# Drain of the convolution stage: four engines' program order redrawn, last three exponentials in one block

## The edit

The exponentials' buffers `below` and `exps` become one buffer with three places, in which the exponential is taken in place. The three exponentials of batches 5, 6 and 7 stand together on ScalarE behind `answer(0)`, and the three `weigh` calls together on VectorE behind `place(7)`. The order of the drain is redrawn on all four lists; reading batch 7's counts is moved out of `place(7)`, behind the second tile list. GpSimd's program text is the same, but its scatters of batches 5, 6 and 7 wait for the moved `weigh` calls. In the convolution loop itself only the buffer's place changes.

```diff
+ROUTED_AT_ONCE = 3
-        below = sb("below", [P, TILES, EXPERTS])
-        exps = sb("exps", [P, TILES, EXPERTS])
+        below_of = sb("below", [P, ROUTED_AT_ONCE, TILES, EXPERTS])
...
             def exps_of(b):
                 if live(b, BATCHES):
                     act.wait_ge(g0["below"], b + 1)
-                    wait(act, g0["score"], b)
-                    nc.scalar.activation(exps[:, :, :], below[:, :, :], ACT.Exp)...
+                    nc.scalar.activation(below_of[:, b % ROUTED_AT_ONCE, :, :], below_of[:, b % ROUTED_AT_ONCE, :, :], ACT.Exp)...
...
  # ScalarE
             gate_row(0)
-            exps_of(5)
             high_row(2)
+            gate_row(1)
             x1_of(6)
-            exps_of(6)
-            gate_row(1)
             high_row(3)
             gate_row(2)
             x1_of(7)
             high_row(4)
             gate_row(3)
             answer(0)
+            for b in range(5, BATCHES):
+                exps_of(b)
             high_row(5)
-            exps_of(7)
             gate_row(4)
...
  # VectorE, best_at and place
-                wait(dve, g0["exps"], b)
+                wait(dve, g0["score"], b - ROUTED_AT_ONCE + 1)
...
-                if b + 1 in PHASE_ENDS:
+                if b + 1 in PHASE_ENDS[:-1]:
                     read_counts(b)
...
  # VectorE, the drain
             choose(5)
+            scaled_product(7)
+            low_row(0)
             residual(6)
-            low_row(0)
-            scaled_product(7)
             place(5)
-            first_norm(6)
             low_row(1)
             gated_row(0)
+            first_norm(6)
             residual(7)
-            weigh(5)
             low_row(2)
+            gated_row(1)
+            first_norm(7)
             choose(6)
-            first_norm(7)
-            share_tiles(1)
-            gated_row(1)
             low_row(3)
-            list_tiles(1)
-            place(6)
             gated_row(2)
             turned_row(0)
-            first_shares()
-            weigh(6)
+            place(6)
             low_row(4)
             choose(7)
             gated_row(3)
             turned_row(1)
-            first_steps()
+            place(7)
+            weigh(5)
+            weigh(6)
+            weigh(7)
+            share_tiles(1)
             low_row(5)
-            place(7)
-            share_rest()
             gated_row(4)
             turned_row(2)
-            weigh(7)
+            list_tiles(1)
+            read_counts(7)
+            first_shares()
+            first_steps()
             low_row(6)
             gated_row(5)
             turned_row(3)
+            share_rest()
...
  # TensorE
             load_expert(0)
+            projection(7)
             row_transpose(0)
-            projection(7)
             rank_of_rows(5)
             pre_transposes(7)
             row_transpose(1)
             up_products(0)
             output(7)
-            x1_transposes(6)
             row_transpose(2)
             up_products(1)
+            x1_transposes(6)
+            row_transpose(3)
+            hidden_transposes(0)
+            up_products(2)
             gate_logits(6)
-            row_transpose(3)
-            up_products(2)
-            hidden_transposes(0)
             x1_transposes(7)
-            rank_of_rows(6)
             row_transpose(4)
+            hidden_transposes(1)
+            down_product(0)
             up_products(3)
             gate_logits(7)
-            hidden_transposes(1)
-            down_product(0)
-            row_transpose(5)
-            rank_of_rows(7)
-            up_products(4)
+            rank_of_rows(6)
             hidden_transposes(2)
             down_product(1)
+            row_transpose(5)
+            up_products(4)
+            rank_of_rows(7)
```

More of the change, by code:

```diff
@@ L714, in exps_of @@
                     act.wait_ge(g0["below"], b + 1)
-                    wait(act, g0["score"], b)
-                    nc.scalar.activation(exps[:, :, :], below[:, :, :], ACT.Exp).then_inc(g0["exps"], 1)
+                    nc.scalar.activation(below_of[:, b % ROUTED_AT_ONCE, :, :], below_of[:, b % ROUTED_AT_ONCE, :, :], ACT.Exp).then_inc(g0["exps"], 1)
             def hidden_rows(b):
@@ L1054, in best_at @@
                 last.then_inc(g0["choice"], 1)
-                wait(dve, g0["exps"], b)
-                V.tensor_tensor(below[:, :, :], top[:, :, :], top[:, :, 0:1].to_broadcast([P, TILES, EXPERTS]),
+                wait(dve, g0["score"], b - ROUTED_AT_ONCE + 1)
+                V.tensor_tensor(below_of[:, b % ROUTED_AT_ONCE, :, :], top[:, :, :], top[:, :, 0:1].to_broadcast([P, TILES, EXPERTS]),
                                 ALU.subtract).then_inc(g0["below"], 1)
@@ L1223, in weigh @@
                 dve.wait_ge(g0["exps"], b + 1)
-                V.reduce_sum(denom[:, :], exps[:, :, :], axis=AX.X).then_inc(g0["weigh"], 1)
+                V.reduce_sum(denom[:, :], below_of[:, b % ROUTED_AT_ONCE, :, :], axis=AX.X).then_inc(g0["weigh"], 1)
                 dve.wait_ge(g0["weigh"], 2 * b + 1)
@@ L1227, in weigh @@
                 dve.wait_ge(g0["weigh"], 2 * b + 2)
-                V.tensor_tensor(rows_by_k[:, b, :, :, AT_SCORE], exps[:, :, 0:TOP_K],
+                V.tensor_tensor(rows_by_k[:, b, :, :, AT_SCORE], below_of[:, b % ROUTED_AT_ONCE, :, 0:TOP_K],
                                 rdenom[:, :].unsqueeze(2).to_broadcast([P, TILES, TOP_K]), ALU.mult).then_inc(g0["score"], 1)
```

## The program it belongs to

```python
x = _layernorm(x + _L0_attn_ref(x, ...))     # in_proj, grouped causal conv, silu gate, norm, MLP, out
# _L0_ffn_ref:
scores = softmax((x2d @ gate_w.T), axis=1)   # 8 experts
top_scores, sel = top_k(scores, 2)
routed_in = x2d[token_idx] * top_scores      # rows sorted by expert
h = silu(xe @ w1[e]) * (xe @ w3[e])          # hidden 352
out = out + h @ w2[e]                        # then summed back by token
```

## Baseline

| what | value |
|---|---|
| median of three runs | 340.89 us |
| the profiled execution's own time | 342.02 us |
| its span in the profile | 340.1 us |
| TensorE matmul busy | 306.9 us (90%) |
| VectorE busy | 252.4 us (74%) |
| ScalarE busy | 192.7 us (57%) |
| GpSimd busy | 154.9 us (46%) |
| mean granted TensorE clock | 0.978 of full speed |

### Its profile

How to read it: one execution, slowest core, us unless ns; L and a number is a source line. 1 busy time by engine, 2 the same in 40 slices (tenths; PEclk the granted TensorE clock), 3 DMA queues, 4 the chain that set the end, 5 groups by cost and what they waited for, 6 DMA issues and landing times.

```text
span 340.1 us, 8882 instructions
## 1 busy us (share of the span) xinstructions
PE 306.9 (90%) x2896; PEld 281.1 (83%) x2896; DVE 252.4 (74%) x850; ACT 192.7 (57%) x401; POOL 154.9 (46%) x225
## 2 busy tenths in 40 slices
PE   2979999997689999999976999998889999999992
PEld 1868989986679999998965777776779999999992
DVE  3818988887988589689753689878995677767744
ACT  3135876665464465465456466564757676867332
POOL 0013487774556756984887553311130433234210
PEclk9979999999799999999996999999999999999999
DMA  7991011103235725223404000000000000000001
GB/s 212 421 403 66 2 40 37 38 25 68 50 73 120 246 75 185 58 72 95 118 24 118 32 2 2 2 5 2 1 2 0 18 0 18 15 15 0 16 18 35
DMA packets 17051, 23.22 MB, mean 68 GB/s; under 512 B 3440, under 2 KB 14448, under 8 KB 16224
## 3 DMA queue, kind: packets, MB, share of 16 engines
q1 hardware_dynamic: 14016, 17.84, 17.1%
q0 software_dynamic: 2272, 4.69, 4.1%
q10 hardware_dynamic: 720, 0.14, 0.2%
HBM read 16.93 MB, written 6.73 MB: 70 GB/s over the span
## 4 chain that ended last, share of the span: by engine, by line
PE 53%; DVE 10%; POOL 5%; issue 4%; ACT 3%; DMA 1%; POOLq 0%; DVEq 0%; SPq 0%; ACTq 0%
PE ps L2033 9%; PE ps L2034 8%; PE ps L1862 6%; PE ps L1642 4%; PE ps L1644 3%; PE ps L1643 3%; PE ps L2097 3%; PE ps L1850 3%; PE ps L1977 2%; POOL answers L571 2%; PE ps L1955 2%; PE ps L1964 2%; PE ps L1994 2%; PE ps L1930 1%; DMA out<-sb_work 1%
## 5 line engine op out<-in xcount | busy, mean ns | idle before, releaser
L2033 PE MATMUL ps<-sb_w_hi,sb_fh_hi 128*128 128x256 f32 x256 | 61.2, 283 | 1.2 <-DVE sb_w_lo L932 0.6
L2034 PE MATMUL ps<-sb_w_lo,sb_fh_hi 128*128 128x256 f32 x256 | 59.8, 278 | 0.0
L2033 PEld LDWEIGHTS ps<-sb_w_hi,sb_fh_hi 128*128 128x128 f32 x256 | 48.2, 188 | 2.4 <-issue 1.1
L2034 PEld LDWEIGHTS ps<-sb_w_lo,sb_fh_hi 128*128 128x128 f32 x256 | 48.2, 188 | 0.0
L479 POOL DMA_INDIRECT routed<-sb_rows_of,sb_row x32 | 32.1, 1002 | 15.5 <-issue 10.3
L619 POOL TENSOR_TENSOR sb_w_lo<-sb_x_in,sb_w_hi 128x256 fp32r<-128x256 f32 x24 | 17.5, 758 | 34.9 <-DVE sb_w_hi L1586 34.9
L1862 PE MATMUL ps<-sb_w,sb_stage 128*128 x234 | 32.6, 275 | 0.0
L1642 PE MATMUL ps<-sb_w_hi,sb_rT_hi 128*128 x78 | 28.9, 370 | 3.4 <-ACT sb_stage L752 3.4
L463 POOL TENSOR_TENSOR sb_veps_h<-sb_mv_h,sb_eps 128x2 f32<-128x2 f32 x16 | 4.6, 287 | 55.8 <-DVE sb_mv_h L945 50.3
L571 POOL DMA_INDIRECT answers<-sb_stage x24 | 24.1, 1004 | 11.6 <-issue 5.9
L1862 PEld LDWEIGHTS ps<-sb_w,sb_stage 128*128 128x128 f32 x234 | 29.2, 192 | 0.1
(11 more groups left out here) (301 smaller groups left out, 920.2 us busy)
## 6 DMA issues: line engine op xcount, KB each, us to landing
sb_stage<-in_w SPq DMA_DIRECT2D x2, 1408.0 KB, 13.8
sb_stage<-routed SPq DMA_DIRECT2D x24, 65.0 KB
sb_w<-in_w SPq DMA_DIRECT2D x1, 1536.0 KB, 18.5
sb_x_in<-in_x_tok SPq DMA_DIRECT2D x1, 1024.0 KB, 9.4
sb_x_in<-in_ff_h SPq DMA_DIRECT2D x1, 1024.0 KB, 6.5
sb_xT_in<-in_ff_h SPq DMA_DIRECT2D x1, 1024.0 KB, 5.1
sb_got_first<-answers SPq DMA_DIRECT2D x4, 256.0 KB, 3.4
sb_w<-answers SPq DMA_DIRECT2D x4, 256.0 KB, 3.5
```

The lines of the kernel that those rows point to most:

```text
L2033: mm(dst, w_hi, x_hi, start=start, stop=False)
L2034: last = mm(dst, w_hi, x_lo, start=False, stop=stop and exact)
```

## Measured

New time over old: 1.0257, so slower.

The changed kernel takes 349.84 us (median of ten runs, 347.77 to 350.32); the kernel before, run beside it, takes 340.68 us (ten runs, 339.18 to 342.93). The ratio is 1.0257, 95% interval 1.0229 to 1.0286: slower by about 9.2 us.

A forecast was written before the change was run, and what follows sets the result against it. The drain before about 98 us was taken to bound the change: VectorE's crowded row steps gave plus 4.3 us, tile 9's load plus 7.8; allowing for pessimism it took plus 6, predicting 346.8 us, range 341.5 to 350.0.

The forecast's parts named there:

- VectorE is nearly full, and the change only adds places where it must stand: In the drain before about 98 us: the change removes none of VectorE's work and only adds waits; no separate size given.
- The cycle for the rank of batch 7: TensorE and VectorE, tile 2: hidden transposes wait for turned_row(1) behind choose(7); batch 7's rank, behind up_products(4), ready near 96.8 us.
- VectorE idles some 2.4 us: VectorE in the drain: it stands some 2.4 us for batch 7's rank, ready near 96.8 us.
- low_row(5) near 100.0 us, the up products of tile 7 near 106.8: Drain, after weighs and list steps crowd on VectorE: these instead of 96.3 and 102.5 us, plus 4.3 us.
- Tile 9's load chain: weigh(5) ends near 97.7 us, scatters land by 104.6, then pads and load: transpose near 112.6 us, plus 7.8 us.
- The block taken alone: Exponentials together on ScalarE: removes TensorE's gate waits of 2.55 and 0.90 us and a few slow-clock microseconds, about 4 us gained.
- The chain had said 7.8: Batch 5's weights through scatters, pads and load to tile 9's transpose, near 112.6 us: plus 7.8 us.
- the discount: On the whole drain estimate: taken as perhaps a few microseconds pessimistic, so plus 6 was chosen with plus 7.8 us in hand.

## Looking back

### Why the kernel became slower, and where the prediction was right or wrong

**The cause.** The main cause is TensorE's new order. With TensorE's list alone put back, everything else changed, the kernel took 341.9 us against 341.15 us before; with all lists changed it took 349.84 us against 340.68. A batch's rank is a small group of matmuls on TensorE without which VectorE cannot place the batch's rows, and all that VectorE's list has behind that step waits with it. The new order puts the transposes of the hidden rows of tiles 1 and 2 ahead of work that VectorE needs next: the gate logits of batch 7 and the rank of batch 6 stand behind those of tile 1, the rank of batch 7 behind those of tile 2. These transposes in turn wait for `turned_row` of the tile before, a copy that is the last thing on VectorE's list before it needs the rank. VectorE stood idle for 4.34 and 4.06 us, its work unchanged (252.4 us busy before, 252.9 after), and the weights of batch 5 and the list steps behind the second stand came late. Moving one small group of matmuls, the rank of batch 7, ahead of the transposes of tile 2 gave 346.46 us, 3.4 us less. How the other 4.5 us or so divide between the logits of batch 7 and the rank of batch 6 was not tried, nor was TensorE's new order with all three exponentials where they were.

**The second floor.** The late weights of batch 5 hold its scatters, and these hold the load of tile 9: it can start no earlier than its rows land (the load's floor) and no earlier than the tiles before it are through (the row steps' floor). In the changed kernel the load's floor lies 1.67 us above the other. With the block of exponentials and late weights alone put into the old lists the kernel takes 347.87 against 341.15 us, 6.7 us more. So the two parts of the change do not add up: on the old TensorE order, the block is harmless with the other new lists (341.9 us) and costs 6.7 us without them. Lifting one floor leaves the other: the two steps that make the second tile list, moved into VectorE's first idle stretch, left the time no better (351.44 us, tile 9 standing 4.30 us for its rows), two weigh calls moved early gave 348.38 us, both together 345.27 us. That the two moves bring more together than each alone fits the medians, but four runs each do not settle it: the fastest run with the two weigh calls alone, 346.32 us, lies only 0.3 us above the slowest with both, 346.03.

Point by point:

- *VectorE is nearly full, and the change only adds places where it must stand.* Right, and this decided the sign. The cycle for the rank of batch 7 was named rightly too: hidden transposes behind turned_row, turned_row behind choose, the rank behind the up products. A stand for the rank of batch 6 was not named.
- *VectorE idles some 2.4 us, and the rank of batch 7 is ready near 96.8 us.* Mis-sized: that was for one stand, and it was 4.06 us, after another of 4.34 us; the rank came at 98.7 us. TensorE ran most of these groups at its lower clock, after standing: from the hidden transposes of tile 1 until VectorE had the rank of batch 6 it took 4.2 us at a granted clock of 0.59, and from those of tile 2 to the rank of batch 7 3.9 us at 0.60. At the full clock the same groups take about 2.6 and 2.4 us, an estimate from rows of the kernel before (hidden transposes 0.33, down product 0.67, up products 1.04, gate logits 0.37, some 0.2 us from the rank to VectorE). Up products followed each other by 0.29 us there instead of 0.16. The page "TensorE: Matmul & The Clock Gate" of the Trainium skill describes this under "HAM oscillation — how this bites in real kernels": waits inside a loop send TensorE back to half rate, so the next stretch starts cold. The trace agrees, with a granted clock of 0.70, 0.64 and 0.67 in three windows of 5 us from 95 us on, where 1.0 is 2.4 GHz and 0.5 is 1.2 GHz.
- *low_row(5) near 100.0 us, the up products of tile 7 near 106.8.* They came at 101.79 and 109.51 us. The list steps themselves were sized well: three weighs 1.49 us, the two list steps 1.20 and 1.54.
- *Tile 9's load chain ends near 112.6 us.* Close, 113.38, and in part by luck, as errors cancelled: weigh(5) ended at 99.66 instead of 97.7 us and the scatters landed at 106.7 instead of 104.6; from that landing to the transpose of tile 9 it then took 6.7 us instead of 8.0. The 8.0 came from the kernel before, where the four pads took 3.31 us (2.66 after) and tile 9's transpose did not wait for its load.
- *The block taken alone is worth about 4 us.* Wrong in sign. With the block alone in the old lists TensorE's waits for the gate did fall from 3.4 to 1.3 us, but the tiles came no sooner, and with the late scatters the kernel took 6.7 us more. I had both facts in hand and still credited the block as if nothing depended on its weights. The page "ScalarE: Activation LUTs" of the Trainium skill, section "What ACT_TABLE_LOAD costs", puts a switch of tables at about 2.66 us, a load of 1283 ns and a drain. The traces agree on the load, 1.28 us, but show no drain: in the kernel before, a load, an exponential and the load back took 2.82 us (94.77 to 97.59 us), about 1.4 us a switch. The change took two of these loads out (401 ScalarE instructions before, 399 after), and no gain shows in the time.
- *As my drain may be a few microseconds pessimistic, I take plus 6.* This is the step that missed, against 9.2 us measured. The chain had said 7.8 (its own figures, 112.6 less 104.7, give 7.9), and the discount went the wrong way: a walk along the lists by full-clock durations was optimistic here, where TensorE kept standing. The measured 349.84 us lies just under the upper bound of 350.0 us.

In the traces batch 7 reaches the drain, the stretch where the last batches' steps stand between those of the first tiles, 1.5 us earlier after (its copy of the hidden rows is at 75.42 against 76.90 us), so that the drain itself lost about 10 us. That head start arises between 22 and 26 us, ahead of the first exponential, where the execution before had a granted clock of 0.66 and the one after 1.00. The traces of the six experiments' kernels have 1.00 there too, and of the kernel before there is only one trace, whose time of 342.02 us is 1.3 us above its median. So the head start is probably that one execution's and not the change's, but this is not shown.

### What to carry to other kernels

When engines run fixed lists, follow each new order round the circle of who waits for whom: a step that waits for the end of another engine's list must not stand ahead of what that engine needs next. Batching steps to save a fixed cost delays everything that hangs on the first of them, here scatters and a load two engines away, so price the batch by its first user. When two floors lie close together, an experiment that lifts one can show little or nothing; lift both before either is called harmless.

### What the runs showed of the hardware

One long stand cost more than its length. With the tile list moved into VectorE's idle stretch, TensorE stood 4.30 us in one piece, and the two tiles that followed took 5.81 us instead of 4.21 in the changed kernel, at a granted clock of 0.76 instead of 1.00 in that window. With the block of exponentials alone in the old lists it stood 4.96 us, and the same two tiles took 6.60 us. GpSimd's indirect scatters of 128 rows followed each other every 1.27 us, started 0.8 us after VectorE had written the weights, and the last landed about 2.4 us after its start.
